# Key copies on VectorE, transposes as TensorE fillers, and a reordered start in a six-layer decoder

### What is the reference?

```python
x = _L0_xattn_ref(x, ctx_512, ...)       # q = x@Wq+bq; k,v from ctx; softmax over tokens; norm(pred + x)
x = _L1_xattn_ref(x, ctx_512, ...)       # softmax(Q K^T * s) V Wo + bo + x
x = _L2_xattn_ref(ctx_512, x, ...)       # six times step() below
x = _L3_xattn_ref(x, ctx_512, ...)       # as L0

def step(t, p):
    skv, sq, sow, sob, ckv, cq, cow, cob, w1, b1, w2, b2, pg, pb = p
    tn = _ln(t, norm_g, norm_b)
    t = _mha(tn, tn, skv, sq, sow, sob, tgt_mask) + t
    tn = _ln(t, norm_g, norm_b)
    t = _mha(src, tn, ckv, cq, cow, cob, src_mask) + t
    tn = _ln(t, pg, pb)
    t = t + (jax.nn.relu(tn @ w1 + b1) @ w2 + b2)
    return (t, None)
```

### Which lines change?

It has four parts. Context keys of layers 1 to 5 (three copies in each) are copied out of PSUM by VectorE and no longer by ScalarE; layer 0 stays. `keep` issues transposes (one instruction each) and no longer matmuls (two instructions each), with new counts, mostly twice the old. L0's `bq` is loaded behind `x`, and shares the semaphore of `Wv` and `bv`, so the key biases wait for all three. L0's value operand moves ahead of both score matmuls, on VectorE its copy too, and ScalarE issues the large load of the mask one copy earlier.

```diff
--- before.py
+++ after.py
@@ -326,11 +326,11 @@
 PRE = Ring("pre", PRE_CQ + PRE_TQ + [("small", 0)], 3)
 SQUARES = 4
 
-ON_VECTOR = {"v", "V", "cv", "cV", "fin", "out", "v3", "s3", "p3"}
+ON_VECTOR = {"v", "V", "ck", "cv", "cV", "fin", "out", "v3", "s3", "p3"}
 
 
 def by_vector(ring, event):
-    return event[0] in ON_VECTOR or event[0] == "o" and event[3] % 2 == 0
+    return event[0] in ON_VECTOR and event[:2] != ("ck", 0) or event[0] == "o" and event[3] % 2 == 0
 
 
 def turned_by_vector(unit, n):
@@ -359,8 +359,8 @@
                 return sem("L3_in"), 8 * 16
             if s == "L1":
                 return sem("L1_in"), 5 * 16
-            if name in ("Wv", "bv"):
-                return sem("L0_values_in"), 2 * 16
+            if name in ("bq", "Wv", "bv"):
+                return sem("L0_values_in"), 3 * 16
             return sem(f"{s}_{name}_in"), 16
 
         ident = sb("ident", [P, P])
@@ -564,11 +564,11 @@
                   .then_inc(sem("small_in"), 16)
             for d in range(2):
                 sp.dma_start(ctx_in[0:M, :, d, :], a["ctx_512"].rearrange("b m c -> m b c")).then_inc(sem("ctx_in"), 16)
-            load("L0", "bk", "bq")
+            load("L0", "bk")
             for b in range(B):
                 sp.dma_start(X[:, b * TB:(b + 1) * TB, :], a["x"][b].rearrange("(t p) e -> p t e", p=P))\
                   .then_inc(sem(f"x_in{b}"), 16)
-            load("L0", "Wv")
+            load("L0", "bq", "Wv")
             load_rows(bv["L0"], "L0", "bv", loaded("L0", "bv")[0])
             load("L1", "Wk", "bk", "Wq", "bq", "Wv")
             load_col(gam_col, "L0", "gamma")
@@ -964,16 +964,16 @@
             def keep(n, bank=W_ps[2]):
 
                 for i in range(n):
-                    nc.tensor.matmul(bank[:, i % TB * P:(i % TB + 1) * P], ident[:], ident[:], start=True, stop=True)
+                    nc.tensor.transpose(bank[:, i % TB * P:(i % TB + 1) * P], ident[:], ident[:])
 
             pe.wait_ge(sem("consts"), 2)
-            keep(3)
+            keep(5)
             pe.wait_ge(sem("ctx_in"), 32)
             for b in range(B):
                 last = nc.tensor.transpose(S_ps[0][:, b * M:(b + 1) * M], ctx_in[0:M, b, :, :].rearrange("p d c -> p (d c)"),
                                            ident[0:M, 0:M])
             last.then_inc(sem("ctx_turned"), 1)
-            keep(2)
+            keep(3)
             pe.wait_ge(sem("ctx_sb"), 1)
             key_operands("L0", S_ps[1]).then_inc(sem("L0_k"), 1)
             pe.wait_ge(sem("L0_Wq_in"), 16)
@@ -986,14 +986,13 @@
             key_biases("L0", S_ps[1][:, 0:B]).then_inc(sem("L0_c"), 1)
             pe.wait_ge(sem("x_in1"), 16)
             turned(X, 1, T_ps[1]).then_inc(sem("A_turned"), 1)
+            value_operand("L0", sum_ps).then_inc(sem("L0_v"), 1)
             pe.wait_ge(sem("L0_G_sb"), 1)
             for b in range(B):
                 pe.wait_ge(sem("A_xt"), b + 1)
                 nc.tensor.matmul(T_ps[b][0:M, :], Go["L0"][:, b, :], XT[:, b * T:(b + 1) * T],
                                  start=True, stop=True).then_inc(sem("L0_scores"), 1)
-                if b == 0:
-                    value_operand("L0", sum_ps).then_inc(sem("L0_v"), 1)
-            keep(4)
+            keep(8)
             for b in range(B):
                 pe.wait_ge(sem("L0_vo"), b + 1)
                 token_values("L0", b, T_ps[b]).then_inc(sem("L0_pred"), 1)
@@ -1046,22 +1045,22 @@
                 last = nc.tensor.matmul(S_ps[0][0:M, i * P:(i + 1) * P], vT1[:, i, :], wo1[:], start=True, stop=True)
             last.then_inc(sem("L1_vo"), 1)
             pre(*PRE_CQ)
-            keep(4, sum_ps)
+            keep(8, sum_ps)
             second_turn(0)
             second_tokens(1)
-            keep(1, sum_ps)
+            keep(2, sum_ps)
             pe.wait_ge(sem("L1_vo_sb"), 1)
             second_values(0)
             second_scores(1)
             pre(*PRE_TQ, ("small", 0))
-            keep(2, sum_ps)
+            keep(4, sum_ps)
             pe.wait_ge(sem("bad_rows"), 1)
             pe.wait_ge(sem("unmasked"), SQUARES)
             pe.wait_ge(sem("L1_c_sb"), 1)
             nc.tensor.matmul(S_ps[1][0:1, 0:1 + SQUARES], ones[:], bad_parts[:], start=True, stop=True).then_inc(sem("bad_sum"), 1)
+            keep(8, sum_ps)
+            second_turn(1)
             keep(4, sum_ps)
-            second_turn(1)
-            keep(2, sum_ps)
             second_values(1)
             pe.wait_ge(sem("pads_zero"), 1)
             pe.wait_ge(sem("flag"), 1)
@@ -1161,13 +1160,13 @@
                         c = (i * TB // 2 + t) * P
                         last = nc.tensor.transpose(T_ps[i][:, t * P:(t + 1) * P], oT[:, 1, c:c + P], ident[:])
                     last.then_inc(sem("tail_turned"), 1)
-                keep(12)
+                keep(26)
                 for i in range(2):
                     pe.wait_ge(sem("tail_norm"), i + 1)
                     for t in range(TB // 2):
                         last = nc.tensor.transpose(S_ps[i][:, t * P:(t + 1) * P], XN[:, TB + i * TB // 2 + t, :], ident[:])
                     last.then_inc(sem("tail_turned"), 1)
-                    keep(3)
+                    keep(6)
                 pe.wait_ge(sem("ff_in"), 32 * L)
                 for i in range(2):
                     pe.wait_ge(sem("tail_xt"), i + 1)
@@ -1194,7 +1193,7 @@
                     last = nc.tensor.matmul(S_ps[0][0:M, cols2(i)], Go["L3"][:, 1, :], XT[:, T:2 * T][:, cols2(i)],
                                             start=True, stop=True)
                 last.then_inc(sem("tail_scores"), 1)
-                keep(6)
+                keep(12)
                 pe.wait_ge(sem("L3_vo"), 2)
                 for i in range(2):
                     for t in range(TB // 2):
@@ -1306,9 +1305,9 @@
             nc.scalar.activation(XT[:, 0:T], T_ps[0][:], ACT.Copy).then_inc(sem("A_xt"), 1)
             act.wait_ge(sem("L0_G"), 1)
             score_copy("L0", S_ps[0]).then_inc(sem("L0_G_sb"), 1)
+            load_mask(slice(0, KEYS), "mask_in")
             act.wait_ge(sem("L0_c"), 1)
             nc.scalar.activation(c_key[0:M, :], S_ps[1][0:M, 0:B], ACT.Copy, scale=shrink).then_inc(sem("L0_c_sb"), 1)
-            load_mask(slice(0, KEYS), "mask_in")
             act.wait_ge(sem("A_turned"), 2)
             nc.scalar.activation(XT[:, T:2 * T], T_ps[1][:], ACT.Copy).then_inc(sem("A_xt"), 1)
             for b in range(B):
@@ -1537,13 +1536,12 @@
                 for event in events:
                     work(PRE, event, 0)
 
+            dve.wait_ge(sem("L0_v"), 1)
+            value_copy("L0", sum_ps).then_inc(sem("L0_v_sb"), 1)
             dve.wait_ge(sem("L0_c_sb"), 1)
             for b in range(B):
                 dve.wait_ge(sem("L0_scores"), b + 1)
                 token_least(b, T_ps[b]).then_inc(sem("L0_masked"), 1)
-                if b == 0:
-                    dve.wait_ge(sem("L0_v"), 1)
-                    value_copy("L0", sum_ps).then_inc(sem("L0_v_sb"), 1)
             dve.drain()
             for b in range(B):
                 scaled_values("L0", b)
```

### What does the profiler show before the change?

One profiled execution on the slowest core, in us unless ns is written; L12 is line 12 of the kernel. 1 busy time (PEld: TensorE's weight loads), 2 busy tenths in 40 slices (PEclk: granted clock), 3 DMA queues, 4 the chain that ended last, 5 costly groups with the idle time before them and its releaser, 6 DMA issues.

```text
span 1060.0 us, 20691 instructions
## 1 busy us (share of the span) xinstructions
PE 1025.4 (97%) x5236; PEld 615.5 (58%) x5236; DVE 717.0 (68%) x4485; ACT 811.6 (77%) x3540; POOL 393.8 (37%) x407
## 2 busy tenths in 40 slices
PE   8899999999999999999999999999999999999996
PEld 6655556565456665545655555656655566555565
DVE  4766786556788566778665578655678755677845
ACT  4787997576998576899666799766799867689852
POOL 4233443233443233443333344323344323344322
PEclk9999999999999999999999999999999999999999
DMA  8322000003000002200003200001300000000000
GB/s 235 88 61 68 1 21 2 1 20 109 20 21 1 2 1 80 68 2 21 1 2 80 68 1 21 1 1 33 103 14 21 2 1 1 21 1 1 2 1 24
DMA packets 31818, 32.39 MB, mean 31 GB/s; under 512 B 3998, under 2 KB 27726, under 8 KB 30926
## 3 DMA queue, kind: packets, MB, share of 16 engines
q1 hardware_dynamic: 29390, 28.80, 9.4%
q10 hardware_dynamic: 2304, 2.20, 0.7%
HBM read 30.47 MB, written 0.52 MB: 29 GB/s over the span
## 4 chain that ended last, share of the span: by engine, by line
PE 86%; DVE 8%; issue 3%; ACT 1%; DVEq 1%; POOL 1%; POOLq 0%
PE S L1090 23%; PE T L1102 12%; PE sum L1132 10%; PE W L901 8%; PE sum L1116 7%; PE W L956 4%; PE W L925 4%; PE W L843 3%; PE W L880 3%; PE W L863 2%; PE W L858 2%; PE W L920 2%; DVE XN L1468 2%; DVE Pb L1620 2%; PE W L834 2%
## 5 line engine op out<-in xcount | busy, mean ns | idle before, releaser
L1382 ACT ACTIVATE Pb<-Pb,mn 128x128 f32<-128x128 f32 (+1 forms) x1536 | 560.5, 370 | 42.4 <-DVE mn L1620 42.1
L708 POOL TENSOR_TENSOR Pb<-Pb,rsum 128x512 f32<-128x512 f32 (+2 forms) x336 | 325.4, 971 | 582.3 <-DVE rsum L1628 582.3
L1382 ACT ACTIVATION_READ_ACCUMULATOR Pb<-Pb,mn 128x1 f32 x1536 | 293.0, 191 | 0.0
L1620 DVE CUSTOM_DVE_ANT_0 Pb<-S,late_bias 128x128 f32<-128x128 f32 x768 | 175.6, 285 | 130.4 <-PE S L1090 130.1
L1102 PEld LDWEIGHTS T<-ident,Pb 128*128 128x128 f32 (+2 forms) x1296 | 163.9, 146 | 155.1 <-issue 119.7
L1090 PE MATMUL S<-GV,XT 128*128 128x512 f32 x384 | 199.6, 607 | 1.6 <-DVE mn L1620 0.8
L1102 PE MATMUL T<-ident,Pb 128*128 128x128 f32 (+2 forms) x1296 | 197.4, 273 | 1.2 <-POOL Pb L708 1.2
L1638 DVE COPY PT<-T 128x512 f32<-128x512 f32 (+1 forms) x240 | 156.3, 651 | 57.1 <-PE T L1102 55.7
L1620 DVE CUSTOM_DVE_ANT_0 Pb<-S,cross_bias 128x77 f32<-128x77 f32 x768 | 132.4, 232 | 70.4 <-PE S L1090 68.0
L1132 PE MATMUL sum<-PT,Vc 128*128 128x512 f32 (+2 forms) x264 | 134.4, 599 | 0.0
L1090 PE MATMUL S<-Gc,XT 128*128 128x462 f32 (+1 forms) x288 | 126.7, 521 | 0.6 <-DVE mn L1620 0.5
(11 more groups left out here) (213 smaller groups left out, 1071.1 us busy)
## 6 DMA issues: line engine op xcount, KB each, us to landing
sakv<-in_L_xattn_sa_kv SPq DMA_DIRECT2D x6, 1024.0 KB, 5.0
caq<-in_L_xattn_ca_q SPq DMA_DIRECT2D x6, 512.0 KB, 8.0
saq<-in_L_xattn_sa_q SPq DMA_DIRECT2D x6, 512.0 KB, 6.2
cakv<-in_L_xattn_ca_kv SPq DMA_DIRECT2D x12, 256.0 KB, 7.8
saow<-in_L_xattn_sa_ow SPq DMA_DIRECT2D x6, 512.0 KB, 4.0
w<-in_L_xattn_ff_w SPq DMA_DIRECT2D x12, 256.0 KB, 3.0
caow<-in_L_xattn_ca_ow SPq DMA_DIRECT2D x30, 96.0 KB, 2.5
GV<-in_mask_BxSxS_ik ACTq DMA_DIRECT2D x1, 1536.0 KB, 9.3
```

The source lines that it names most:

```text
L708: nc.gpsimd.tensor_tensor(rows, rows, r, ALU.mult).then_inc(sem(f"{unit.name}_weights"), 1)
L1382: last = nc.scalar.activation(Pb[:, s, t * w:(t + 1) * w], Pb[:, s, t * w:(t + 1) * w], ACT.Exp, bias=mn[:, s, t:t + 1], scale=-1.0, accum ...
L1620: last = nc.vector.tensor_tensor_reduce(out=Pb[:, s, cols], in0=S_ps[n % 2][:, cols], in1=row_bias, scale=1.0, scalar=3.4e38, op0=ALU.add, ...
```

### How fast was the old version?

| | |
|---|---|
| median of 3 runs | 1062.09 us (1061.21 to 1063.03) |
| profiled execution, its own time | 1062.09 us |
| profiled execution, span | 1060.0 us |
| TensorE matmul busy | 1025.4 us, 97% |
| ScalarE busy | 811.6 us, 77% |
| VectorE busy | 717.0 us, 68% |
| GpSimd busy | 393.8 us, 37% |
| mean DMA rate | 31 GB/s |

### What did the forecast say?

The prediction took TensorE to bound the kernel, at 86% of the chain. It summed 1062.1 - 0.5 (key copies) - 0.3 (start) = 1061.3 us, with 1057 to 1070 as the range.

### Did it help?

The kernel now needs 0.56% more time.

The changed kernel took 1067.70 us (median of 4 runs, 1067.32 to 1069.06) against 1061.75 us (4 runs) of the kernel before beside it: 5.95 us more, ratio 1.0056, 95% interval 1.0039 to 1.0075. It is slower by 0.6%, which is small but outside the noise. The forecast was 1061.3 us, 0.8 us less than before.

What follows compares the result with a forecast made beforehand.

Steps and rivals of the forecast that it cites:

- The bound: Whole kernel: TensorE fills 86% of the chain that ended last; only its own sequence or a copy it awaits moves the end.
- The step on the key copies: Decoder: 15 copies move from ScalarE to VectorE, neither filling the chain; between -1.5 and +1 us, middle -0.5.
- The step on the start: Start: shorter fillers save about 0.25 us, key biases also wait for the values' bias row; -0.3 us in all.
- The place of the value operand: Start: operand goes ahead of the first scores, leaving the place between them; VectorE's second minimum starts about where it did.
- The fillers' gain: Start: five transposes stand for three two-instruction matmuls and three for two; three instructions fewer save about 0.25 us.
- The strongest rival: Start and last feed-forward: transposes as fillers let TensorE's clock fall, kernel about 1070 us; chance of slower 0.33.

### Why was the prediction wrong?

The main cause of the 5.95 us is that TensorE waits longer, in two places. In the decoder, five waits for a PSUM bank grew by 0.54 us each, 2.7 us in all, because the key copies now stand ahead of the value copies on VectorE: with the key copies put back on ScalarE the changed kernel took 1064.70 us and not 1067.70 us, so they cost 3.0 us. In the start, TensorE waits for the row `bv` (1.66 us in the changed kernel), and behind that wait its clock rose later: what was left without the key copies, 2.9 us against the kernel before, is the start, and the start's part alone gave +3.07 us on the kernel before.

**The bound was named rightly.** TensorE's own sequence fills 86% of the chain before and 85% after, and the prediction said that only what delays a copy TensorE waits for could move the end. It did not look for that copy, nor for the transfer.

**The step on the key copies failed.** It weighed engine loads (7.6 us off ScalarE, some 9 us onto VectorE), found that neither engine fills the chain, and put -0.5 us; a gain had no ground, as no wait was named that would get shorter. What counts is the place in VectorE's list. At each layer boundary the keys and values of the context that one run of matmuls made wait in two PSUM banks, and the next such run fills the same two banks. Before, ScalarE had emptied the keys' bank (169.5 us at the first boundary) before VectorE reached the values (171.69 us); after, VectorE does both in turn, keys first, 0.52 us from the key copy's start to the first value copy's. TensorE's wait there went from 0.90 us to 1.44 us in four layers and from 0.85 to 1.39 us in one. With this part alone, on the kernel before, the decoder fell back by 2.6 us in five jumps at these boundaries. The copies themselves were not dear: 0.589 us in the median against 0.556 us on ScalarE, and VectorE's busy time grew by 7.1 us and not by 9. (The 0.651 us that the prediction took for a 512-column copy is the mean of a group of two shapes; the 512-column copies alone took 0.676 us.) The trace of before had the place already: a wait of 0.90 us at line 822 in four layers, marked only as "issue", that ended 0.10 us after VectorE's value copies, and the same in the fifth, marked as a wait for them. Five times a key copy of 0.56 us, 2.8 us, could have been read from it.

**The step on the start failed.** The prediction said that the key biases now wait for the row `bv` too and gave that wait no price; it put the whole start at -0.3 us. The row landed 4.1 us after its issue at 4.14 us in the kernel before, at 8.2 us; the key biases ran from 7.03 us. That alone is over 1 us, and the trace of after shows 1.66 us of wait (0.76 to 1.79 us in the four kernels that have it). With the key copies on ScalarE and the rest of the change in place, the decoder ran 2.62 us late; when `bq` got its own semaphore and early load back, so that the wait at the key biases was gone, it ran 1.0 us late, and the median time fell from 1064.70 to 1063.55 us. The wait is thus roughly half of the start's loss.

**The rest of the start's loss went with TensorE's clock.** With the wait in place and the key copies on ScalarE, the key biases began 1.5 us late and VectorE's second token minimum 2.66 us late: 1.2 us came between them. There TensorE makes the token scores, four instructions that took 1.92 and 1.08 us before and 3.70 us in that kernel. The granted clock reached 1.00 (2.4 GHz) at 10.8 us in the kernel before, in the middle of the scores, and at 14.9 us in that one, behind them. The place of the value operand was judged neutral, by the words that VectorE's second minimum should start about where it did; it started at 14.02 us and not at 12.20 us. With the wait in place, moving the operand back between the scores changed nothing (the lag in the decoder was 2.75 us against 2.62 us). Without the wait, the operand ahead of the scores still went with a late rise, at 13.4 us, and a second minimum 1.0 us late. Why the clock rose late in all five kernels with a part of the start's change is not shown.

**The fillers' gain was lost.** The gain of about 0.25 us from shorter fillers was there (the second stretch of fillers took 0.85 us and not 1.14 us, and the projection of the context's keys began 0.4 us sooner), but TensorE then stood idle for the row, so it was lost in the wait.

**The strongest rival had the right side and the wrong mechanism.** It said slower, 1070 us, because transposes would not hold TensorE's clock. With the fillers alone turned into transposes the kernel took 1062.03 us against 1061.79 us, the granted clock stayed at 1.00 from 10.5 to 1054.9 us, and the last feed-forward took 3.59 us. The Trainium skill, in "TensorE: Matmul & The Clock Gate", Part 4, states that transposes do not count as busy for the clock the way matmuls do. In this kernel, where fillers stand between real matmuls, the measurement decides: the ratio was 1.0006 (0.9995 to 1.0017), and the clock rose at 10.5 us with transposes in the fillers' place and at 9.3 and 10.8 us with matmuls. So the slow transposes at 5.87 us, on which the rival leaned, ran ahead of a rise that came no later for the fillers' sake. That the range held 1067.7 us is owed to this rival and not to a mechanism that was foreseen.

**The clock fell inside the decoder too.** In the changed kernel's profiled execution it fell to 1.2 GHz for 3.4 us, 1.2 us behind the end of two of the five longer waits, and cost 1.7 us each time. This execution took 2 us more than the median, so these falls are probably no fixed part of the 5.95 us. In kernels with the copies on ScalarE no fall was seen at these boundaries (six profiles, 30 boundaries); with the copies alone moved none was seen either in its five. So a link to the longer wait is possible and not shown: two falls in ten longer waits against none in thirty shorter ones can be chance.

**What stays open.** The changed kernel's profiled execution was 7.84 us late at the end of the decoder, of which two falls of the clock are 3.4 us: the rest, 4.4 us, is less than the 5.95 us of the medians. Its start was 1.84 us late, and 2.6 to 2.8 us in the two other profiles with all or nearly all of the start's change and transposes as fillers; with such a start the sum is 5.2 to 5.5 us. The key copies alone gave +4.05 us where the jumps sum to 2.6 us. Part of that profile's lag lies in the start, whose code was not touched: the mask row for the cross-attention landed late (14.8 us after its issue, 9.8 us in the trace of before), and the clock fell at 36.6 us. The profile with the fillers alone changed has the same late landing (12.7 us) and a start 1.2 us late, at 1063.45 us, 1.4 us above that kernel's median, so such starts occur in kernels whose start was not touched. But all seven runs with the key copies alone took 1065.38 us or more, at least 3.6 us above the 1061.79 us of before, two of them at a mean granted clock of 0.998; a late start by chance in the one profiled execution does not explain that, and about 1 us of this part's cost on the kernel before stays open. The mask's earlier load was not tried by itself, and it was in place in every kernel with a part of the start's change.

### What carries over to other kernels?

When an eviction moves to another engine, do not add up engine loads: find the instruction that refills its buffer, see which copy ends last in front of it, and put the moved copy's duration on that wait, once for each repetition. When a wait is merged onto a shared semaphore, price it by the landing of the slowest transfer on it, minus the time at which the waiting instruction ran before. Where the clock has not yet risen, add what a later rise would cost the instructions behind the wait. When a wait is marked only as "issue", look for the copy that ends just ahead of its end, and check in the code whether it empties the bank that is filled next; here it ended 0.10 us ahead in both kernels.

### What did the runs show of the hardware?

In the kernel before, TensorE was busy nearly without a gap from 1.57 us, yet its matmuls ran at the slow clock (two 512-column instructions in 1.92 us, against 1.08 us for the second such pair). The record of the granted clock begins only at 10.8 us, with 1.00, so the 1.00 that the page prints for the start says nothing of the time before. The rise came at 9.3 to 10.8 us in the three kernels with the old start and at 13.0 to 15.2 us in the five others.

Each of the two falls inside the decoder lasted 3.4 us and cost 1.7 us. One behind the start, at 37.2 us in the kernel with the start's part alone, cost 1.2 us: a later wait of TensorE, for the context's keys and values at line 822, was 0.68 us there and 1.12 us in the kernel before.

Fillers of transposes, at one instruction each and eight instructions in 1.04 us, kept the clock as well as fillers of matmuls, at two instructions each and eight in 1.05 us: 1062.03 against 1061.79 us.
